# Gathers of a mixture of experts issued around the last expert stores, with a token's rows numbered by expert

**Profiler page.** How to read it: one execution, slowest core, us unless ns; L and a number is a source line. 1 busy time by engine, 2 the same in 40 slices (tenths; PEclk the granted TensorE clock), 3 DMA queues, 4 the chain that set the end, 5 groups by cost and what they waited for, 6 DMA issues and landing times.

```text
span 986.0 us, 17866 instructions
## 1 busy us (share of the span) xinstructions
PE 933.2 (95%) x6175; PEld 427.1 (43%) x6176; DVE 706.4 (72%) x1211; ACT 516.5 (52%) x1034; POOL 460.0 (47%) x325
## 2 busy tenths in 40 slices
PE   6999999879999999999999998999999999999998
PEld 3444444323433444444343445665444444444453
DVE  5585766669999999999999994587544444444356
ACT  2442222239999999999999994211222222222211
POOL 2053343306787677677777786202122222222175
PEclk9999999989999999999999999899999999999999
DMA  8952424459888888787878665622686788898265
GB/s 305 249 160 107 139 86 138 119 132 157 146 128 140 135 135 146 139 134 147 145 126 145 108 108 156 240 78 54 194 260 192 232 266 256 270 282 264 77 186 158
DMA packets 293761, 163.67 MB, mean 166 GB/s; under 512 B 271936, under 2 KB 271936, under 8 KB 291264
## 3 DMA queue, kind: packets, MB, share of 16 engines
q1 hardware_dynamic: 252896, 131.61, 55.7%
q0 software_dynamic: 7008, 22.81, 7.0%
q10 hardware_dynamic: 33792, 8.39, 4.9%
HBM read 69.85 MB, written 26.28 MB: 97 GB/s over the span
## 4 chain that ended last, share of the span: by engine, by line
PE 52%; POOL 21%; issue 9%; DVE 8%; ACT 5%; DMA 4%; ACTq 0%; POOLq 0%; SPq 0%; DVEq 0%
POOL arena_a L1707 19%; PE ps L862 15%; PE ps L874 8%; PE ps L637 6%; PE ps L614 6%; PE ps L810 4%; PE ps L654 4%; ACT arena_a L1044 3%; DVE span_max L1290 3%; PE ps L854 2%; DMA q_t<-parts 2%; PE ps L739 2%; PE ps L821 2%; PE ps L696 1%; DMA arena_a<-in_wq 1%
## 5 line engine op out<-in xcount | busy, mean ns | idle before, releaser
L1290 DVE TENSOR_REDUCE span_max<-ps 128x1 f32<-128x481 f32 (+2 forms) x400 | 351.2, 904 | 19.5 <-PE ps L654 11.5
L1044 ACT ACTIVATE arena_a<-ps,exp_bias,q_step 128x962 uint8<-128x962 f32 (+1 forms) x288 | 329.8, 1156 | 23.0 <-DVE exp_bias L1310 12.6
L1707 POOL CAST arena_a<-arena_a 128x3072 bf16<-128x3072 uint8 x100 | 273.7, 2747 | 122.0 <-DMA arena_a<-arena_a 112.7
L654 PE MATMUL ps<-arena_a,q_t 128*128 128x481 bf16 (+1 forms) x864 | 224.0, 373 | 20.3 <-DVE span_max L1290 8.3
L862 PE MATMUL ps<-arena_a,xt 128*64 x480 | 153.5, 463 | 1.8 <-ACT xt L1109 1.0
L864 PE MATMUL ps<-q_t,xt 128*64 128x352 f32 x480 | 153.5, 463 | 0.0
L654 PEld LDWEIGHTS ps<-arena_a,q_t 128*128 128x128 bf16 x864 | 62.0, 98 | 149.8 <-ACT arena_a L1044 70.9
L1099 ACT COPY proj_r<-ps 128x128 f32<-128x128 f32 (+1 forms) x129 | 25.3, 269 | 179.1 <-PE ps L821 165.5
L862 PEld LDWEIGHTS ps<-arena_a,xt 128*64 128x64 f32 x480 | 63.0, 137 | 80.0 <-issue 78.0
L696 PEld LDWEIGHTS ps<-v_q,arena_a 128*128 128x128 bf16 x2400 | 75.9, 96 | 27.9 <-POOL arena_a L1707 9.5
L637 PE MATMUL ps<-arena_a 128*128 128x512 f32 (+1 forms) x192 | 83.0, 578 | 4.5 <-ACT xt L1007 3.6
(11 more groups left out here) (195 smaller groups left out, 1109.9 us busy)
## 6 DMA issues: line engine op xcount, KB each, us to landing
arena_a<-in_w_up SPq DMA_DIRECT2D x19, 1408.0 KB, 6.5
arena_a<-in_w_down SPq DMA_DIRECT2D x19, 768.0 KB, 9.2
key_parts<-parts SPq DMA_DIRECT2D x23, 512.0 KB, 2.7
expert_out<-xt POOLq DMA_DIRECT2D x30, 256.0 KB
arena_a<-in_ctx_t SPq DMA_DIRECT2D x3, 1536.0 KB, 14.1
expert_out<-xt SPq DMA_DIRECT2D x11, 256.0 KB, 2.9
arena_a<-in_wkv SPq DMA_DIRECT2D x2, 1024.0 KB, 12.8
token_rows<-xt SPq DMA_DIRECT2D x7, 256.0 KB, 13.1
```

The lines of the kernel that those rows point to most:

```text
L654: last = mm(ps[:, bank + b, 0:w], q_t[:, head, t * P:(t + 1) * P], k_t[head % NK][:, a:a + w], start=True, stop=True)
L1044: nc.scalar.activation(halves[:, :, a:a + w], ps[:, bank:bank + 2, 0:w], ACT.Exp, bias=exp_bias[:, n % 2:n % 2 + 1], scale=step_of, accum_ ...
L1290: v.tensor_reduce(span_max[:, n % 2, j:j + 1], ps[:, bank:bank + len(blocks), 0:w], AX.XY, ALU.max).then_inc(s_max, 1)
L1707: p.tensor_copy(p_t[n % NPT].rearrange("p c q -> p (c q)").rearrange("p (j i) -> p j i", j=2), pt_u8[n % NT8].rearrange("p (i j) -> p j i" ...
```

**Old kernel.**

| what | value |
|---|---|
| time, median of 3 runs | 987.2 us (986.6 to 987.58) |
| the profiled execution | 987.98 us |
| its span | 986.0 us |
| granted TensorE clock, mean | 0.989 |
| busy share of the span | PE 95%, DVE 72%, ACT 52%, POOL 47% |
| loads of token rows, 900 to 987 us, from issue to landing, median | 4.0 us |
| marking of slots, L1444 and four times L1449, DVE | 1.20 us and 1.79 us |
| first gather starts, last gather starts | 939.69 us, 976.39 us |

**Computes.**

```python
scores = softmax(xt @ Wg.T)                       # 16 experts
# the best 2 of 4 groups by their maximum, then the best 4 experts within them
topi = top_k(masked, 4)[1]
weights = take_along_axis(scores, topi, axis=1)
combine = zeros((T, E)).at[arange(T)[:, None], topi].add(weights)
h = silu(einsum('td,eid->eti', xt, W1)) * einsum('td,eid->eti', xt, W3)
expert_out = einsum('eti,edi->etd', h, W2)        # inner width 352
y = einsum('etd,te->td', expert_out, combine)
z = silu(xt @ Ws1.T) * (xt @ Ws3.T) @ Ws2.T       # two shared experts
out = x + tanh(g_ffn) * (y + z)
```

**Patch.** A token's four choices were numbered by their rank among the scores; now they are numbered by expert, through running sums over the 16 experts. So choice 0 of every token lies in an earlier part of the list than choice 3. The 28 gathers go by choice first and tile of tokens second, where they went by tile first. Each expert has at least two units (`MIN_UNITS = 2`), which raises the bound MAXT on the number of tiles from 35 to 39. The last pair of tiles leaves the loops of GpSimd and VectorE and is written out. In it, GpSimd waits for earlier stores and issues gathers between the loads and the stores. VectorE adds two gathered sets ahead of the shared steps, and all additions are done ahead of the tail's gate. On TensorE the turns of the tail's hidden rows stand before the last of the three parts of the last full down product, where they stood behind it.

```diff
--- before.py
+++ after.py
@@ -51,7 +51,7 @@
 
     HR = P // 2
     UNITS = (NTOK + HR - 1) // HR
-    MIN_UNITS = 1
+    MIN_UNITS = 2
     MAXU = max(MIN_UNITS * few + min((E - few) * UNITS, (NTOK * TOPK - (E - few)) // HR + E - few)
                for few in range(E - TOPK + 1))
     MAXT = 2 * ((MAXU + 3) // 4) + 1
@@ -71,7 +71,7 @@
         return (1, u) if u < PRE else (0, u - PRE)
 
 
-    ADDED = [0, 4, 10, 16, 21, 26, 4 * T]
+    EARLY, ADDED = 2, [6, 11, 16, 21, 26, 4 * T, 4 * T]
     POS_STEP = 2
     TURN_STEP = 5
     POS, TOT, TOKENS = 0, T * E, (T + 1) * E
@@ -173,7 +173,7 @@
         tile_token = sb("tile_token", [P, 2], mybir.dt.int32)
 
 
-        n_pairs = sb("n_pairs", [P, 2], mybir.dt.int32)
+        n_pairs = sb("n_pairs", [P, 3], mybir.dt.int32)
         weight_col = sb("weight_col", [P, NU], mybir.dt.int32)
         weight_need = sb("weight_need", [P, NU], mybir.dt.int32)
         end_step = sb("end_step", [P, E], mybir.dt.int32)
@@ -273,6 +273,9 @@
 
         past = word_room(NU * E).rearrange("p (s e) -> p s e", e=E)
         prefix = past[:, 0:E, :]
+        PAD = E // 2
+        runs = [part_words[:, i * T * (PAD + E):(i + 1) * T * (PAD + E)].rearrange("p (t e) -> p t e", t=T) for i in range(2)]
+        order = logit
         over = word_room(E * (UNITS - MIN_UNITS)).rearrange("p (e t) -> p e t", e=E)
         pick = word_room(T * E).rearrange("p (t e) -> p t e", e=E)
         unit_expert, unit_tmp = word_room(NU), word_room(NU)
@@ -855,6 +858,17 @@
                               arena_a[0:IW[c], bass.ds(col + UPC + c * D, D)], start=(c == 0), stop=(c == IC - 1))
                 last.then_inc(s_y, 1)
 
+            def down_around(u, col, q, between):
+
+                pe.wait_ge(s_ht, u + 1)
+                pe.wait_ge(s_ya, u - 1)
+                for c in range(IC):
+                    if c == IC - 1:
+                        between()
+                    last = mm(ps[:, 6 + q, :], h_t[0:IW[c], q, c * P:(c + 1) * P],
+                              arena_a[0:IW[c], col + UPC + c * D:col + UPC + (c + 1) * D], start=(c == 0), stop=(c == IC - 1))
+                last.then_inc(s_y, 1)
+
             def up_halves(s, q, col, w, bank):
 
                 pe.wait_ge(s_right_up[w], s + 1)
@@ -900,6 +914,8 @@
                     find_tokens()
                 if u == PRE:
                     down_halves(number - 1, number - PRE - 1, column_before, 1 - q)
+                elif u == SU - 1:
+                    down_around(number - 1, column_before, 1 - q, lambda: transpose_hidden(number, q))
                 elif u:
                     down(number - 1, column_before, 1 - q)
 
@@ -952,7 +968,6 @@
             for k in range(POST):
                 shared(PRE + k, pairs * 2 + PRE + k, shared_step(PRE + k)[1], BEHIND_COL,
                        BEHIND_COL if k else last_column)
-            transpose_hidden(pairs * 2 + SU - 1, (SU - 1) % 2)
             down_tails(pairs * 2 + SU - 1, (SU - 1) % 2)
 
 
@@ -1395,11 +1410,18 @@
                 for t in range(1, T):
                     link(v.tensor_tensor(sel_before[:, t, :], sel_before[:, t - 1, :], sel[:, t - 1, :], ALU.add))
                 v.tensor_tensor(sel_total[:, :], sel_before[:, T - 1, :], sel[:, T - 1, :], ALU.add).then_inc(s_sel, 1)
+                for run in runs:
+                    link(v.memset(run[:, :, 0:PAD], 0.0))
+                link(v.tensor_copy(runs[0][:, :, PAD:], sel[:, :, :]))
+                for i, k in enumerate((1, 2, 4, 8)):
+                    a, b = runs[i % 2], runs[1 - i % 2]
+                    link(v.tensor_tensor(b[:, :, PAD:], a[:, :, PAD:], a[:, :, PAD - k:PAD + E - k], ALU.add))
+                link(v.tensor_tensor(order[:, :, :], runs[0][:, :, PAD:], sel[:, :, :], ALU.mult))
 
             def weigh_ranks():
 
                 for j in range(TOPK):
-                    link(v.scalar_tensor_tensor(pick[:, :, :], rank[:, :, :], float(j), score[:, :, :],
+                    link(v.scalar_tensor_tensor(pick[:, :, :], order[:, :, :], float(j + 1), score[:, :, :],
                                                 ALU.is_equal, ALU.mult))
                     link(v.tensor_reduce(weight_j[:, j, :], pick[:, :, :], AX.X, ALU.add))
                 link(v.tensor_scalar(weight_j[:, :, :], weight_j[:, :, :], gates[:, 1:2], None, ALU.mult))
@@ -1418,7 +1440,7 @@
                 link(v.tensor_reduce(first_unit[:, :], prefix[:, :, :], AX.X, ALU.add))
                 link(v.tensor_tensor(end_unit[:, :], first_unit[:, :], units_of[:, :], ALU.add))
                 link(v.tensor_scalar(end_step[:, :], end_unit[:, :], 0.5, PRE + 0.25, ALU.mult, ALU.add))
-                for less in range(2):
+                for less in range(3):
                     link(v.tensor_scalar(n_pairs[:, less:less + 1], end_unit[:, E - 1:E], 0.25, 0.375 - less, ALU.mult,
                                          ALU.add))
 
@@ -1426,7 +1448,7 @@
                 link(v.tensor_tensor(slot_of[:, :, :], ps[:, 0, POS:POS + T * E].rearrange("p (t e) -> p t e", t=T),
                                      first_unit[:, :].unsqueeze(1).to_broadcast([P, T, E]), ALU.add))
                 for j in range(TOPK):
-                    link(v.scalar_tensor_tensor(pick[:, :, :], rank[:, :, :], float(j), slot_of[:, :, :],
+                    link(v.scalar_tensor_tensor(pick[:, :, :], order[:, :, :], float(j + 1), slot_of[:, :, :],
                                                 ALU.is_equal, ALU.mult))
                     link(v.tensor_reduce(slot_j[:, j, :], pick[:, :, :], AX.X, ALU.add))
                 link(v.tensor_copy(slot_i[:, :, :], slot_j[:, :, :]))
@@ -1570,27 +1592,35 @@
                 routed(b * 2 + 1, 1, col1, lambda: keep_routed(b * 2, 0, b * 16))
 
             keep_pair(1, True)
-            with dve.Fori(2, pairs) as b:
+            with dve.Fori(2, before_last) as b:
                 keep_pair(b, False)
 
             def add_gathered(n):
 
-                t, j = divmod(n, TOPK)
+                j, t = divmod(n, T)
                 rows = P if t < T - 1 else TAIL
                 dve.wait_ge(s_gat[n % NGATHER], 16 * (n // NGATHER + 1))
                 if j:
-                    dve.wait_ge(s_comb, n)
+                    dve.wait_ge(s_comb, n - T + 1)
                 v.scalar_tensor_tensor(y_sb[0:rows, t, :], gathered[0:rows, n % NGATHER, :],
                                        weight_j[0:rows, j, t:t + 1], y_sb[0:rows, t, :],
                                        ALU.mult, ALU.add).then_inc(s_comb, 1)
 
+            third_last = dve.value_load(n_pairs[0:1, 2:3], min_val=(MINT + 1) // 2 - 2, max_val=MAXT // 2 - 2)
+            last_pair = before_last * 2
+            col1 = routed(last_pair, 0, right_column(last_pair), lambda: keep_routed(last_pair - 1, 1, third_last * 16))
+            routed(last_pair + 1, 1, col1, lambda: keep_routed(last_pair, 0, before_last * 16))
+            dve.wait_ge(s_ya, PRE)
+            for n in range(EARLY):
+                add_gathered(n)
+
             def finish(t, kept):
 
-                dve.wait_ge(s_comb, (t + 1) * TOPK)
+                dve.wait_ge(s_comb, (TOPK - 1) * T + t + 1)
                 dve.wait_ge(s_ya, kept)
                 dve.sem_inc(s_store, 1)
 
-            added, finished = 0, 0
+            added, finished = EARLY, 0
             for k in range(POST):
                 u = PRE + k
                 gate(pairs * 2 + u, u % 2, u == SU - 1)
@@ -1605,10 +1635,10 @@
                 while added < ADDED[k]:
                     add_gathered(added)
                     added += 1
-                    if added == (finished + 1) * TOPK and finished < k:
+                    if added == (TOPK - 1) * T + finished + 1 and finished < k:
                         finish(finished, pairs * 2 + u)
                         finished += 1
-                while added >= (finished + 1) * TOPK and finished < k:
+                while added >= (TOPK - 1) * T + finished + 1 and finished < k:
                     finish(finished, pairs * 2 + u)
                     finished += 1
             for t in range(finished, T - 1):
@@ -1753,21 +1783,53 @@
                         store_rows(b * 2 + q - 2, q)
 
             move_pair(0, True)
-            with pool.Fori(1, pairs) as b:
+            before_last = pool.value_load(n_pairs[0:1, 1:2], min_val=(MINT + 1) // 2 - 1, max_val=MAXT // 2 - 1)
+            with pool.Fori(1, before_last) as b:
                 move_pair(b, False)
-            for q in range(2):
-                store_rows(pairs * 2 - 2 + q, q)
-            for q in range(2):
-                pool.wait_ge(s_ys[q], pairs * 16)
-                pool.sem_inc(s_all_out, 1)
-            for n in range(T * TOPK):
-                t, j = divmod(n, TOPK)
+
+            def gather(n):
+
+                j, t = divmod(n, T)
                 rows = P if t < T - 1 else TAIL
                 if n >= NGATHER:
                     pool.wait_ge(s_comb, n - NGATHER + 1)
```

(34 more changed lines are left out.)

**Outcome.** Change in run time: +0.56%.

The changed kernel takes 993.34 us (median of five runs, 991.54 to 994.62); the kernel before took 986.6 us beside it (five runs, 986.27 to 987.58). The ratio is 1.0056 with a 95% interval of 1.0041 to 1.0072: slower by 5.5 us (4.0 to 7.1). The profiled execution took 994.62 us.

A forecast was written before the change was run, and what follows sets the result against it. TensorE was taken to work almost without a gap from about 927 us to the end. 987.2 - 0.8 (end) + 2.2 (stall) + 0.3 (marking) = 988.9 us, range 987.3 to 990.8.

The forecast's parts named there:

- Early gathers and additions remove nothing from TensorE's path by themselves: From about 927 us to the end: TensorE works almost without a gap, gathers and additions run beside it; no gain.
- GpSimd holds back the last load, ScalarE waits for it, TensorE stalls: Last but one tile: the unused load lands at 926.0 us, ScalarE's copy waits, TensorE stalls until 926.6, some 2.2 us.
- All later work shifts by the stall: Behind the last but one tile's stall: all later work moves back with it, adding 2.2 us to the sum.
- The turns of the tail's hidden rows, moved inside the last full down product, save 0.8 us: At the end: the tail's product starts at about 979.5 us instead of 980.31, 0.8 us less.
- the last gate no longer waits for VectorE's additions: At the end: the last additions precede the last gate, formerly waiting for VectorE (978.52); given beside the 0.8 us gain.
- Marking slots for 40 instead of 36 tiles costs 0.3 us: On the way to the first tile: MAXT rises from 35 to 39, marking grows by a ninth, 0.3 us more.
- The new running sums delay nothing: On VectorE: the new running sums fall into its idle time; no term in the sum.

**Why the prediction was wrong.**

The prediction said 988.9 us, a loss of 1.7 us; the kernel before took 986.6 us and the changed one 993.34 us, 5.5 us (4.0 to 7.1) more by the ratio. **The main cause is one load of token rows, of a tile behind the last one whose data nobody uses. GpSimd now issues it behind the wait for a landed store and four gathers, 8.24 us later on the clock of the trace (924.10 instead of 915.86 us, 0.70 of it a shift of all work there). ScalarE waits for it before it copies hidden rows that TensorE needs, so TensorE stood still for 3.78 us and then ran at a granted clock of 0.50, the lower of its two levels, for over 5 us.** With that load alone moved ahead of the store's landing and the gathers, and all gathers left early, the kernel took 0.999 of the time before (0.9972 to 1.0009).

Point by point, in stretches of the traces:

- *Early gathers and additions remove nothing from TensorE's path by themselves.* Right. The first gather moved from 939.69 to 916.76 us, yet with the load put first and the turns put back, the stretch from the last but one tile's down product to the end took 61.70 us against 61.66 before. Before the change gathers and additions already ran beside a TensorE that had no gap for them to close: it was busy in all of the 42 us from 934 to 976 us. (Between the six shared steps and the last down product lie 3.1 us of the tail's own up products, which the prediction leaves out; nothing in its sum hangs on them.)
- *GpSimd holds back the last load, ScalarE waits for it, TensorE stalls.* The mechanism was right, and its size too small: 2.2 us were predicted, TensorE resumed 3.95 us late (928.99 us, from which 0.70 us of earlier shift is taken off, against 924.34). The missing 1.7 us are a sum of small terms. The four gathers and the way to the next copy took 5.60 us, not 5.1 (the second and the fourth took 1.29 and 1.46 us to issue); from the copy of the token column to the load 1.74 us went by, not 1 (the copy took 0.95 us; the trace of the kernel before already had 0.90 us and 1.69 us there for this load, beside 0.21 us and 1.0 us for the load ahead of it); and the landing of the store, the landing of the load and the copies on ScalarE added 0.2, 0.1 and 0.2 us.
- *All later work shifts by the stall.* This is the step that failed: it took the work behind the stall at its old speed. The clock fell: the granted clock was 1.00 up to the gap and 0.50 behind it; matmuls that had followed each other after 0.43 us did so after 0.85 us. With the gap filled by matmuls whose result nobody uses, the down product began as late as in the changed kernel, and the stretch to the end took 61.08 us instead of 64.01: the clock alone costs 2.9 us, nearly as much as the gap, and the prediction had no term for it. The Trainium skill describes this in "TensorE: Matmul & The Clock Gate", section "What's actually happening": a gate lets TensorE's clock through at 1.2 GHz after idleness and at 2.4 GHz after sustained work. The trace agrees, 0.50 behind the gap and 1.00 from 937 us on.
- *The turns of the tail's hidden rows, moved inside the last full down product, save 0.8 us.* Nearly right: 0.73 us, by the stretch to the end with the turns put back (61.70) and inside (60.97). The reason given beside it, that the last gate no longer waits for VectorE's additions, had no part: with the additions early and the turns back, the end was as before.
- *Marking slots for 40 instead of 36 tiles costs 0.3 us.* Slightly low: the way from the comparison of experts to the first routed matmul grew by 0.45 us, from 43.71 to 44.16 us, and four further kernels with the change gave 44.03 to 44.12. With no more than the late load added to the kernel before it stayed at 43.70. The marking itself grew by 0.22 us (1.20 to 1.31 and 1.79 to 1.90). Most of the rest is the landing of the first tile's rows, 4.70 us instead of 4.49; whether the change causes that is not shown. The new running sums delay nothing, as predicted: the marking starts 24.55 us after the comparison in both kernels.

Sum: 0.45 us on the way to the first routed tile, 3.95 for the stall, 3.0 for the clock, less 0.7 at the end, is 6.7 us. The two profiled executions differ by 7.0 us. Of that 0.9 is scatter ahead of the routing; and the kernel before had an idle piece of 0.8 us at 862.5 us in its chain that the changed one has not, which hides as much of the loss. So 6.9 us stand against the sum. The timed runs give 4.0 to 7.1.

The range missed for the same reason. With the stall at its measured size the forecast would have come to about 990.7 us, just inside the upper end of 990.8; the 3 us of the clock took it out.

**What to carry to other kernels.**

A wait in an in-order queue can hang on a transfer whose data nobody uses: here ScalarE waited 9.43 us for such a one. Before transfers on a queue are put in another order, list who waits for each of them and by when it must land, the dead ones of a loop's last turn too; better still, though not tried here, leave such a load and its wait out. A stall of TensorE is priced with what follows it: look for the granted clock behind the gap, since here a gap of 3.8 us cost about 3 us more and one of 0.4 us cost nothing more.

**What the runs showed of the hardware.**

- The clock's loss isn't proportional to the gap. Behind 0.41 us of idling (two gathers ahead of the load instead of four) the granted clock stayed at 1.00. Behind 2.82 us (the kernel before, with only its last load issued late) it was 1.00 over the gap and 0.61 over the next 4.4 us, and the first matmul there still ran at full speed. Behind 3.78 us (the changed kernel) it was 0.50 over 5.4 us, from the first matmul on. After 2.82 us TensorE thus fell back when it was already at work again.
- ScalarE's queue is in order, so one wait stopped everything behind it: its copy was due at about 923 us and came at 928.26. The activation behind the copy waits for nothing of the load; the matmuls that it reads had been issued by 924.75 us, and it came at 929.68, where it was due at about 925.3. The Trainium skill says the same of the order, in "PSUM — Partial Sum Buffer", section "Engine vs sequencer instructions", where it calls the queues of ScalarE, VectorE and GpSimd strict FIFO; the trace agrees, with 9.43 us of idling ahead of that one copy.
- Each of the first four gathers, of 128 rows of 2 KB, kept GpSimd busy for 0.95 to 1.46 us, and the next began 0.30 us behind it, so the four delayed what stood behind them in its queue by 5.6 us.
